# Late segment sums with wide one-hots, node loads moved between load rounds, and a three-row bias product

## What was changed

- The three compares of 128x128 of a unit (a column of `local` as scalar) become one compare of 128x384 with both operands broadcast; two of these a pair in place of six. Two waits of locate are left out.
- `x_nodes` is no longer loaded in four parts right behind the first six pairs of messages: one part follows each of rounds 1 to 4. The tables for later stages are loaded after the last round.
- The bias `bo2` is split into three bf16 rows with the sum of the f32 value, repeated four times, and added to four blocks by one product of 3x128 by 3x512 that opens the accumulation. It replaces four one-row f32 products.

```diff
 def locate_pair(nc, dve, t, z, k, x, unit0):
     dve.wait_ge(z.loaded[x % z.ring], ...)
-    wait(dve, z.made, PAIRS * k + (x + 1 - z.ring))
-    wait(dve, z.member_act_ok, 2 * PAIRS * k + 2 * (x + 1 - z.ring))
...
+def classify_wide(nc, dve, t, z, k, x):
+    n = STEP - 1
+    dve.wait_ge(z.local_ok, PAIRS * k + (x + 1))
+    wait(dve, z.made, PAIRS * k + (x - 1))
+    for d in range(2):
+        last = nc.vector.tensor_tensor(z.member[x % 2][:, d, 0:n, :], t.ids16[:, None, :].to_broadcast([P, n, P]),
+                                       z.local[x % z.ring][:, d, 0:n][:, :, None].to_broadcast([P, n, P]), ALU.is_equal)
+    last.then_inc(z.member_ok, 1)
...
@@ sum_messages, SyncE
             for x in range(PAIRS):
                 pair_step(0, x, N, (0, load))
-            for q in range(4):
+            for k in range(1, 5):
+                for x in range(PAIRS):
+                    pair_step(k, x, N, (0, load))
+                q = k - 1
                 sp.dma_start(t.x_nodes[:, q * QB:(q + 1) * QB, :], ...).then_inc(x_loaded, 16)
+            with sp.Fori(5, ROUNDS) as k:
+                for x in range(PAIRS):
+                    pair_step(k, x, N, (0, load))
             for k in range(2):
                 sp.dma_start(t.regs_fine[k:k + 1, :], t.ints_dram_fine[k:k + 1, :]).then_inc(dst_loaded, 16)
             sp.dma_start(t.first_fine[:, :], ...).then_inc(dst_loaded, 16)
-            with sp.Fori(1, ROUNDS) as k:
-                for x in range(PAIRS):
-                    pair_step(k, x, N, (0, load))
             sp.wait_ge(x_loaded, 64)
-            sp.wait_ge(dst_loaded, 48)
+            for k in range(4):
+                sp.dma_start(t.bo2_rows[:, k, :], t.b2_dram[:, D:2 * D]).then_inc(dst_loaded, 16)
+            sp.wait_ge(dst_loaded, 112)
...
@@ sum_messages, VectorE
-                classify_pair(nc, dve, t, z, k, x)
+                classify_wide(nc, dve, t, z, k, x)
...
@@ first_layer_out, TensorE
+                    nc.tensor.matmul(ps_out[r % 2][:, :].rearrange("p (k d) -> p k d", d=D), t.ones3[:, :], t.bo2_rows[:, :, :], start=True, stop=False, skip_group_check=True)
                     for k in range(4):
-                        nc.tensor.matmul(ps_out[r % 2][:, k * P:(k + 1) * P], act1[r % 2][:, k * P:(k + 1) * P], t.weights[:, 3, :], start=True, stop=False)
-                        last = nc.tensor.matmul(ps_out[r % 2][:, k * P:(k + 1) * P], t.ones[0:1, :], t.bo2[:, :], start=False, stop=True)
+                        last = nc.tensor.matmul(ps_out[r % 2][:, k * P:(k + 1) * P], act1[r % 2][:, k * P:(k + 1) * P], t.weights[:, 3, :],
+                                                start=False, stop=True, skip_group_check=True)
```

More of the change, by code:

```diff
@@ L241, in prologue @@
         h = x
-        b2row, b2rest, b2part = sb("b2row", [1, D]), sb("b2rest", [1, D]), sb("b2part", [1, 3, D], BF16)
+        b2row, b2rest, b2part = sb("b2row", [1, 2 * D]), sb("b2rest", [1, 2 * D]), sb("b2part", [1, 3, 2 * D], BF16)
         zero_rows = sb("zero_rows", [P, STEP * MSG])
@@ L325, in _ @@
             for k in range(STEP):
-                sp.dma_start(t.b2_rows[:, k, :], t.b2_dram).then_inc(b2_stored, 16)
+                sp.dma_start(t.b2_rows[:, k, :], t.b2_dram[:, 0:D]).then_inc(b2_stored, 16)
             sp.wait_ge(b2_stored, 80)
@@ L725, in _ @@
             dve.wait_ge(small_made, 1)
-            chain.then(v.scalar_tensor_tensor(b2row[:, :], ps_tot[0][0:1, 0:D], -LOG2, t.rows[:, 0, :], ALU.mult, ALU.add))
-            chain.then(v.scalar_tensor_tensor(t.bo2[:, :], ps_tot[0][0:1, D:2 * D], -LOG2, t.rows[:, 1, :], ALU.mult, ALU.add))
+            chain.then(v.scalar_tensor_tensor(b2row[:, :], ps_tot[0][0:1, 0:2 * D], -LOG2, t.rows[:, :, :].rearrange("p k d -> p (k d)"), ALU.mult, ALU.add))
             chain.then(v.tensor_tensor(t.b_comb[:, :], t.gb[:, 2, :], t.gb[:, 3, :], ALU.add))
@@ L2017, in build @@
         t.w1, t.weights, t.rows = sb("w1", [P, STEP, D]), sb("weights", [P, 6, D]), sb("rows", [1, 2, D])
-        t.gb, t.b_o1, t.bo2, t.b_comb = sb("gb", [P, 4, D]), sb("b_o1", [P, 1]), sb("bo2", [1, D]), sb("b_comb", [P, D])
-        t.b2_rows = sb("b2_rows", [3, STEP, D], BF16)
+        t.gb, t.b_o1, t.b_comb = sb("gb", [P, 4, D]), sb("b_o1", [P, 1]), sb("b_comb", [P, D])
+        t.b2_rows, t.bo2_rows = sb("b2_rows", [3, STEP, D], BF16), sb("bo2_rows", [3, 4, D], BF16)
         t.window_ids_src, t.window_ids_dst = sb("window_ids_src", [P, QS]), sb("window_ids_dst", [P, Q2])
@@ L2030, in build @@
         t.ints_dram_fine, t.nodes_dram_fine = dram("ints_fine", [2, P * Q1], I32), dram("nodes_fine", [P * Q1])
-        t.b2_dram = dram("b2_parts", [3, D], BF16)
+        t.b2_dram = dram("b2_parts", [3, 2 * D], BF16)
         t.flag = sb("flag", [P, 1], I32)
```

## The computation

```python
h    = x @ W_in2f
Wij  = (ssp(edge_attr @ W_f1 + b_f1) @ W_f2 + b_f2) * edge_weight[:, None]
x_ij = h[dst] * Wij                               # one message per edge
agg  = segment_sum(x_ij, src, 6250)               # summed by source node
x    = layernorm(x + ssp(agg @ W_o1 + b_o1) @ W_o2 + b_o2)
x    = layernorm(x + attention_layer(x, src, dst, edge_weight))
```

## Where the time went without the edit

| what | value |
|---|---|
| time, median of 3 runs | 4891.54 us (4888.01 to 4891.71) |
| profiled execution: time, span | 4905.6 us, 4904.0 us |
| late sums: first locate to last locate | 2341.2 to 2564.3 us |
| output stage, 13 steps | about 2569 to 2661 us |
| attention, to the end | from about 2661 us |
| late message load, 258 KB: issue to landing | 2.8 us median |
| granted TensorE clock, 2580 to 2660 us | 0.59, 0.59, 0.78, 0.56 in stretches of 20 us |

### Profiler output for the unedited kernel

How to read it: one execution, slowest core, us unless ns; L and a number is a source line. 1 busy time by engine, 2 the same in 40 slices (tenths; PEclk the granted TensorE clock), 3 DMA queues, 4 the chain that set the end, 5 groups by cost and what they waited for, 6 DMA issues and landing times. The chain is left out here.

```text
span 4904.0 us, 131841 instructions
## 1 busy us (share of the span) xinstructions
PE 3882.2 (79%) x30816; PEld 3447.7 (70%) x30817; DVE 3580.8 (73%) x14481; ACT 2544.5 (52%) x7033; POOL 3295.4 (67%) x3447
## 2 busy tenths in 40 slices
PE   5887889997699999996797877777777777777762
PEld 3676679986698888885684766666666666666662
DVE  5777778876588887775684877777777777777767
ACT  5776767775577777774343433333333333333331
POOL 3677777777777777777000777777777777777771
PEclk8999999998899999998895988888888888888886
DMA  7223245542455555553761222222222222222231
GB/s 221 57 62 72 62 111 144 144 114 69 110 142 144 144 141 143 139 141 90 240 211 30 55 54 54 54 54 54 54 54 54 54 54 54 54 54 54 54 51 32
DMA packets 830295, 450.74 MB, mean 92 GB/s; under 512 B 661959, under 2 KB 694890, under 8 KB 829886
## 3 DMA queue, kind: packets, MB, share of 16 engines
q1 hardware_dynamic: 722046, 210.98, 21.1%
q0 software_dynamic: 108128, 238.36, 16.7%
HBM read 324.52 MB, written 140.90 MB: 95 GB/s over the span
## 5 line engine op out<-in xcount | busy, mean ns | idle before, releaser
L1397 POOL DMA_INDIRECT messages<-msg,place x1708 | 1659.8, 972 | 552.8 <-issue 508.7
L1690 POOL DMA_INDIRECT xg<-x_nodes,source x1660 | 1582.5, 953 | 516.8 <-issue 503.2
L1787 PE MATMUL ps_l<-xg,ewT 128*128 128x129 f32 x3320 | 578.1, 325 | 565.4 <-DMA xg<-x_nodes,source 534.7
L1787 PEld LDWEIGHTS ps_l<-xg,ewT 128*128 128x128 f32 x3320 | 482.1, 222 | 668.4 <-issue 557.8
L1832 ACT COPY ewT<-ps_ewT 128x512 f32<-128x512 f32 x415 | 242.8, 585 | 1325.7 <-PE ps_ewT L1776 1284.3
L1747 DVE SCALAR_TENSOR_TENSOR sums<-sums,shrink,ps_l 128x129 f32 x1660 | 579.4, 349 | 235.4 <-PE ps_l L1787 35.8
L1767 PE MATMUL ps_w<-ident,meta_l 128*128 128x128 f32 x3320 | 732.7, 349 | 10.0 <-DVE other L1717 10.0
L1767 PEld LDWEIGHTS ps_w<-ident,meta_l 128*128 128x128 f32 x3320 | 646.1, 242 | 47.7 <-DVE other L1717 10.4
L1260 PE MATMUL ps_filter<-weights,soft 128*128 128x128 f32 x3416 | 507.8, 293 | 126.4 <-DVE soft L1105 123.9
L1112 DVE SCALAR_TENSOR_TENSOR msg<-ps_filter,meta_ring,hdst 128x128 f32<-128x128 f32 x1708 | 479.7, 344 | 156.8 <-PE ps_filter L1260 147.5
L1260 PEld LDWEIGHTS ps_filter<-weights,soft 128*128 128x128 f32 x3416 | 424.6, 195 | 235.2 <-DVE soft L1105 178.1
(11 more groups left out here) (342 smaller groups left out, 6747.9 us busy)
## 6 DMA issues: line engine op xcount, KB each, us to landing
msg_in_early<-messages SPq DMA_DIRECT2D x420, 258.0 KB
msg_in_late<-messages SPq DMA_DIRECT2D x192, 258.0 KB, 2.8
messages<-msg,place POOLq DMA_INDIRECT x1708
meta_l<-meta_by_dst SPq DMA_DIRECT2D x1660, 2.0 KB
xg<-x_nodes,source POOLq DMA_INDIRECT x1660
f_ones<-filters_by_dst SPq DMA_DIRECT2D x854, 20.0 KB
meta_ring<-meta_by_dst SPq DMA_DIRECT2D x854, 4.0 KB
filters_by_dst<-in_edge_attr POOLq DMA_DIRECT2D x1, 4640.0 KB, 53.8
```

What stands on the lines that cost most here:

```text
L1397: pool.indirect_dma_start(t.messages, bass.IndirectOffsetOnAxis(ap=place[:, u, k:k + 1], axis=0), msg[:, u, k, :], None).then_inc(scattere ...
L1690: pool.indirect_dma_start(xg[u][:, k, 0:D], None, t.x1_dram, bass.IndirectOffsetOnAxis(ap=source[u][:, k:k + 1], axis=0)).then_inc(gathere ...
L1787: last = nc.tensor.matmul(ps_sum[half][:, col:col + MSG], share[b][:, k, :], xg[u][:, k, :], start=True, stop=True)
```

## A guess before measuring

It took VectorE to pace the late sums, the DMA to starve TensorE during node loads, and TensorE to hold the output stage. Savings of 19 + 13 + 25 = 57 us gave 4834 us, range 4808 to 4862.

## Measured

Change in run time: -1.5%.

The changed kernel takes 4820.96 us, median of 5 runs (4820.36 to 4824.62), against 4891.54 for the kernel before (4884.83 to 4913.6): a ratio of 0.9847, interval 0.9832 to 0.9862: 70.6 us faster, beyond the scatter of the runs. The profiled execution has a span of 4823.0 us against 4904.0, so the two traces differ by 81 us. They agree up to the late sums (first locate at 2341.2 and 2341.1 us) and again from the first gather of the attention to the end (2211.2 and 2211.7 us).

What follows compares the result with a forecast made beforehand.

Steps and rivals of the forecast that it cites:

- the late sums: Late sums: TensorE and the two one-hot buffers bind after the compare, so 0.2 us a pair, 19 us over 96 pairs.
- the node loads: Node loads: spread over four rounds, they mostly fit the DMA's unused quarter; 13 us gained of a loss of some 16.
- the bias term: Output stage: one-row products hold 34.3 us, thirteen new products return 6, some becomes waits for VectorE and ScalarE; 25 us gained.
- way to slower: Wide compare at half rate costs 43 us, output stage at clock 0.5 gains only 10; about 4912 us, slower 0.04.
- VectorE set the pace of the late sums: Late sums: six compares hold VectorE 1.18 us a pair, adds 0.71; two wide compares take 0.93, 0.25 less.

## Looking back

### Why the prediction was right, and one term too small

The changed kernel gained 70.6 us by the medians. The forecast was 57, 4834 us with a range of 4808 to 4862, which held the 4820.96. It added three terms: 19 us for the late sums (the last 96 pairs of message units, which VectorE compares and TensorE sums), 13 for the node loads moved out of their way, 25 for the bias product in the output stage. The first two together came out as forecast, 34.0 us for 32. The third was too small by 12 us (37 by these medians), which the 27 us of the range to either side covered.

**Main cause.** The larger part lies in the output stage, and there the removed products are the smaller part of it. In the kernel before, TensorE alternated between products of 128 rows and of one row, eight changes a step. With the one-row products given 128 rows (zeros below the bias), as many products of as many columns, the kernel was 39.5 us faster; with the whole bias change alone, 44.5. From the first to the last step of the stage it was 70.9 us before, 37.1 with 128 rows, 34.0 with the bias change. So 33.8 of 36.9 us came from ending the alternation, and 3.1 from fewer products: a step then takes 2.76 us in place of 3.08, and VectorE is full (4.93 of 5 us).

**Two costs of the alternation.** At full clock a product started 0.42 us after the one before it where rows changed and 0.22 where they did not; a step took 4.58 us and 3.08. Over 12 steps that is 55.0 us against the 37.1 measured with 128 rows: 17.9 us for the changes. The other 15.9, from 70.9 to 55.0, is the clock, an estimate from one trace each. In the kernel before the granted clock was 0.50 to 0.92 through most of the stage (0.50 is the lower of its two levels, 1.2 GHz, and 1.00 the upper, 2.4 GHz; values between are means of both), while TensorE's records left no gap; with 128 rows it was 1.00 from 2583 us on. With the four one-row products together, two changes a step were left: 3.47 us a step, clock 0.95 and 0.91, the stage 42.4 us, the kernel 33.9 us faster. That kernel's output is not that of the kernel before, so it counts for time alone. One-row products in a block took as long as those of 128 rows (1.15 and 1.16 us for four), so it is the change that costs. With equal rows the weights of a product were loaded while the one before still ran, 0.11 us ahead; where rows changed, load and product started together. The Trainium skill's page "TensorEngine Tiling (Array Packing)" (Key Properties) says that a change of tiling mode drains TensorE. The 0.42 against 0.22 us agrees with such a drain if one row and 128 rows are different modes, which no run here shows.

**The step that failed: the bias term, 25 us.** It read the busy time of the one-row products (34.3 us) as work to take away, put 6 back, and took some off for waits. The clock was held at its low level in the sum, and the main products were taken as they were. In the traces those fell from 33.7 to 16.9 us though nothing was changed in them. From the first step of the stage to the first gather of the attention the two traces have 120.0 and 72.8 us: 47.2. The forecast even made a fall of the clock to 0.5 part of its way to slower. It gave no reason for the low clock, and TensorE's records without a gap gave none either. The trace of the kernel before had a row to ask about: at the low clock, 0.22 us without a weight load stood ahead of each change of rows.

```profile
2600.86 0.50 PEld L1546 LDWEIGHTS ps_out<-weights,act_o 128*128 128x128 f32 x2 [0.22 <-issue]
```

**How sure the size is.** The kernel before scatters: 4883 to 4918 us over 22 runs, while the kernel with the bias change alone lies within 4856.5 and 4858.8. The kernels with one-row products among the others differ in how long their output stage runs at the low clock: 70.9, 66.5 and 50.8 us from first to last step in three traces (the kernel before, the wide compare alone, the loads alone). So the gain of the bias is 37 us by the first medians (70.6 less the 34.0 of the late sums) and 44.5 by those of the single change.

**Right: VectorE set the pace of the late sums.** Two wide compares were forecast to hold it 0.93 us in place of 1.18; it was 0.94. One compare of 128x384 lasts 556 ns. The Trainium skill's page "VectorE: DVE Perf Modes" (The TRN2 errata — SBUF-src ops pay a fixed extra latency per instruction) gives (N+151)/0.96 ns for an f32 add of two tensors; by it N = 384 would take an estimated 557 ns, and the 556 here agree, for an equality compare with broadcast operands, one of them bf16. With the wide compare alone a pair fell from 2.16 to 2.01 us, though TensorE had the same work. (The forecast read 2.15 from 85 VectorE instructions in 20 us, nine a pair, which give 2.12.) With the whole change a pair took 1.94, 0.2 less being forecast, and TensorE then was the full engine (19.5 of 20 us), as forecast.

**Right in sum, wrong in its parts.** The 19 us were given to the compare. The compare alone took 15.1 us off the late sums, 0.15 us a pair; 5.2 came from two waits left out of locate (the subtraction that opens a pair on VectorE), which the prediction did not price. That the sum came out is luck to this extent. The waits ask for work on the pair six earlier, yet they cost VectorE time: 0.73 us from the adds to the next locate with them, 0.62 without, and 0.52 against about 0.25 us of idle time at the first pair of each round of six. Whether a wait was still open there, or only took time to pass, is not shown. Put back into the changed kernel they made the late sums 5.2 us longer (194.3 against 189.1) and the kernel 6.6 us slower by medians of two comparisons.

**Right: the node loads.** 13 us were forecast; moved alone they took 13.2 off the late sums. The stretch from 2360 to 2380 us had 71 TensorE records before and 149 after, and no such stretch appeared in rounds 1 to 4, where the DMA then moved about 300 GB/s and TensorE kept its pace. The forecast called the DMA full at 288 GB/s; its share was 0.88 in that row, a mean over 10 us that were full (1.02 to 1.07, 356 to 359 GB/s) and 10 that were not. The three parts, 15.1 + 5.2 + 13.2 = 33.5, make up the 34.0 of the late sums.

**Open.** Why the granted clock falls in some stretches of the alternation and not in others: with the loads moved alone the alternating products ran 45 us at 1.00 and then, in the same order and with no gap in the records, at 0.50. The runs show that the clock stays up without the changes, and mostly with two a step, not what decides.

### What to carry to other kernels

Where TensorE is busy without a pause and the granted clock is still low, look at the order of its products before pricing them: look for changes between row counts, and price a product by the distance of starts at full clock, not by its busy time at the low one. Of the forms tried here, one bias product for a whole bank was fastest (44.5 us), and a bias of full height came close (39.5 us). One-row products together were fast too (33.9 us), but with four sums open in one bank the output changed. A wait for work six pairs back is not free on the engine that sets the pace; two of them took 0.11 us a pair here, and 5.2 us in all reached the end.

### What the runs showed that was not expected

- A product of 128 rows by 128 columns behind one of a single row starts 0.42 us after it, and 0.22 us where both have 128 rows, at a granted clock of 1.00 in both.
- Making the bias matrix 128 times as tall, with zeros, made the kernel 39.5 us faster.
- Message and node loads together reached 346 GB/s from 2360 to 2380 us with TensorE still at 19.72 us of 20; the stretch that starved it in the kernel before had 288 GB/s.
